# Adding a bias table by TensorE instead of VectorE, a first norm passed on tile by tile, and a new order, in a two-layer transformer kernel

## The chip, the cores and the metric

The program runs on the 8 cores of one Trainium2 chip, four on each die. Every core has the same instructions and its own two of the 16 batches; the cores exchange nothing. A core has TensorE (matmuls, PE in the profile; its weight loads are PEld), VectorE (DVE), ScalarE (ACT), GpSimd (POOL) and SyncE (SP), which here only issues DMAs. The metric is the device time of one execution in microseconds, that of the slowest core.

## The reference

Two layers follow one another. Each normalises `x`, runs an attention and a feed-forward block on the normalised `xn`, and adds both to `x`. The first layer, cut to what matters here:

```python
xn = _layernorm(x)                                  # x: 16 batches, 512 tokens, 128 channels
x = x + _L0_attn_ref(xn, ...) + _L0_ffn_ref(xn, ...)

# _L0_attn_ref, 16 heads of 8 channels
xn = _layernorm(x, ln_gamma, ln_beta)               # x is the xn of above: a norm of a norm
q, k, v = proj(Wq) / math.sqrt(DH), proj(Wk), proj(Wv)
scores = jnp.einsum('bhid,bhjd->bhij', q, k)
scores = scores + rel[:, jnp.clip(i[:, None] - i[None, :], 0, 128)]   # the bias
attn = jax.nn.softmax(jnp.where(causal, scores, -jnp.inf))
y = x0 + jnp.einsum('bhij,bhjd->bhid', attn, v)... @ Wo.T

# _L0_ffn_ref: x + mla_attention(rmsnorm(x)) (16 heads, rope, causal), then x + moe(rmsnorm(x)), 4 experts
# second layer: an attention over 16 heads without mask (_L1_attn_ref), and 32 experts, 8 for each token
```

## The kernel before

Each core holds its two batches, b = 0 and 1. The work is cut into items: `("st", 0, 3, 1, 0, 2)` is a score tile of batch 0. One list, `ORDER`, holds all 668 items; it is spelled out by the letters of `TURNS`, a capital for batch 1, each letter taking the next item of one of five streams per batch (the chain of projections and norms, the experts' second matmuls, row maxima, score tiles, values). Every engine runs through the same `ORDER` in program order and does its own part of each item, so the list sets the order on all five queues at once. Semaphores tie the engines together.

Attention comes in six units per batch, a unit being 8 heads of one of the three attentions. `UNITS` has them as (attention, half): unit 0 is (0, 0), the first eight heads of the attention with the bias, and unit 3 is (0, 1), its other eight. Within a unit:

- `mx` items (line 562): TensorE computes scores with queries on the partitions, adds bias or mask by small bf16 matmuls with an identity (line 576), and VectorE takes the row maximum (line 1098). `mrow` transposes the maxima, and a DMA puts them as two more rows into the stacked queries `qst`.
- `st` items (line 589): TensorE computes the transposed scores, minus the maxima, of two heads in two PSUM banks. In the bias attention VectorE adds `biasT` in PSUM (line 1115) and signals `biased`, then ScalarE takes the exponential into `probs` (line 923). There are 12 such items per unit, three steps of four, and 16 adds: the steps hold one, two and one blocks of keys, and a block is biased over 256 columns per head, the last one over 128. An add over two heads is thus one of 512 or 256 elements.
- `pv` items (line 615) multiply `probs` by the values, `fin` items (line 702) transpose and divide.

PSUM has three pairs of banks for `mx`, `st` and the other paired items, taken in turn, one bank for single items (`free3`) and two for sums. TensorE claims a pair when its users of before have freed it.

The front: `ln` takes the statistics of `x` on VectorE, then GpSimd computes the factors of the three norms that follow one another (`rstd_x`, `rstd_za`, `rstd`) as powers of sums. `xn` normalises on VectorE in four token tiles (line 1043) and lets `above_far` prepare the bias table (line 1052), which GpSimd masks (line 1327). ScalarE scales `xn` to `za` and `zb` (line 832), four tiles each; `zT` transposes both and ScalarE writes `zaT` and `zbT` (lines 861, 862); `qk0` projects queries and keys from `zaT` (lines 643, 644). Their bf16 parts go through DRAM into the stacks `qst` and `kst`. `latln`, `latn` and `latT` are the norm of the latent of the second attention. In the second layer `moe1` and `glu` compute an expert's hidden values, `comb` weights them, `down1` sums the experts in one bank, and `y1` transposes the sum (line 755), which VectorE adds to `xt` (line 1186).

Of the kernel before, what the change touches and what calls it, by code (L numbers as in the profile page):

```python
# [13 lines left out]
ALU = mybir.AluOpType  # L14
ACT = mybir.ActivationFunctionType
# [59 lines left out]
def value_items(u):  # L75
# [19 lines left out]
    "cCcccCcccCccCCmCmCcmcmcmmmmmcMMMmCmCCMMCMmMMmmCMsmmMssMsmmmMMsMpMmMpsmMmsmsMMpmspMspMsMCsMppSSSSpSPs"  # L95
    "SPsmPmsmpsmPssSSpmpSSSPspSPmsPmsmMpsmsPMsMpSmpmSSpSMmmPSmSPMsMPsMPssMpsSmspmSmpSMSPMSpSmMPsmPMssPsmp"
    "MssMpMpSSpMMcSScmmPMMPmSScSMMmSPScMSPPSSMcssPPccpsMsdcdssPdcCcppsssdCcspdpsscCdCppMCcpdSCcdccSScCSDS"
    "SPPSSPCDcSSCcDPccCccDcCDcSPScPPDCPCDCDCCCCccmccCdCCmcCcCccccccccccCdccddccccmdCdmmmdccccCccmmdcccccm"
    "CcCcmmdcmcmcddCccccCcmdmMMcdccCMdcmMccccMCdcCMMcddMMCMcDCCmCDmmCCCCCCmDDmMmDCCCCCCCCMsDDsMCsDMspMsCC"
    "CCCCCCmspDsMspsCmMpmsmDsmDpmspsmspsmCCCCCCCMspDCMSpSmSDMSPmSPSMSDCpMSPSMSPSmCCCCCCCCPSPMmSSMPSMSPMss"  # L100
    "PMMsspMsMDsCMpsMspssPpMssppssspspSSSpSSPSSPpSPSSPcSPSPSScPPSSDDPPCCC"
# [33 lines left out]
TILES = positions(["st"])  # L135

MASKED_TILES = {item: n for n, item in enumerate(i for i in TILES if UNITS[i[2]][0] == 1)}
BIASED = {item: n for n, item in enumerate(i for i in TILES if UNITS[i[2]][0] == 0)}
# [63 lines left out]
EVENTS = ["x_in", "out_done", "stats", "rstd_x", "rstd_za", "rstd", "xn", "za", "zb", "lat", "hi", "mid", "rest",  # L202
# [66 lines left out]
def layers_kernel(nc, x, out, w0, w1, w1k, w2, m0_up, m0_down, m0_b2, m0_gate, m1_gate_w, m1_up_w, m1_down_w,  # L269
# [5 lines left out]
    with ctx:  # L275
# [242 lines left out]
        def _(pe):  # L518
# [20 lines left out]
            def transposes(dst, src, n=TT, width=128):  # L539
                for t in range(n):  # L540
                    mm = nc.tensor.transpose(dst[0:width, t * 128:(t + 1) * 128], src[:, t, :], ident[:])  # L541
                return mm
# [38 lines left out]
            def scores_t(item):  # L581
# [4 lines left out]
                for kt, c in steps_of(a)[s]:  # L586
                    q0 = first_query(a, kt)
                    for i in range(2):
# [4 lines left out]
                                              start=True, stop=True)  # L593
# [34 lines left out]
            for item in ORDER:  # L628
                kind, b = item[0], item[1]
                m, e = mem[b], ev[b]  # L630
                if kind == "zT":
                    r = claim(item)
                    pe.wait_ge(e["za"], 1)
                    transposes(PS[:, r, :], m.za)
                    pe.wait_ge(e["zb"], 1)
                    transposes(PS[:, r + 1, :], m.zb).then_inc(sem["full"], 1)
                    if b == 0:
                        warm(WARMING[1])
                elif kind == "qk0":
                    r = claim(item)  # L640
                    freed(pe, ("zT", b))
# [4 lines left out]
                elif kind == "v0":  # L646
                    r = claim(item)
                    pe.wait_ge(sem["w1_in"], 32)
# [40 lines left out]
                elif kind == "st":  # L689
                    u = item[2]  # L690
                    if item[3:] == (0, 0, 0):
                        pe.wait_ge(e[f"nmax{u % 2}"], (u // 2 + 1) * LOADED_MAX)
                        if u == 0:
                            pe.wait_ge(sem["ones"], 16 * 4)
                    scores_t(item)
# [61 lines left out]
                elif kind == "hT":  # L757
                    r = claim(item)
                    pe.wait_ge(e["xn"], 2)
# [54 lines left out]
        def _(act):  # L814
# [33 lines left out]
            for item in ORDER:  # L848
# [665 lines left out]
```

## Time and profile before

| | us |
|---|---|
| median of 3 runs (lowest, highest) | 496.9 (496.26, 498.23) |
| the profiled execution | 498.56 |
| its span on the slowest core, core 6 | 496.7 |
| spans of the 8 cores | 487.9 to 496.7 |

| engine | busy us | share of the span | instructions |
|---|---|---|---|
| TensorE, matmuls | 434.6 | 88% | 3074 |
| TensorE, weight loads | 190.1 | 38% | 3082 |
| VectorE | 327.4 | 66% | 585 |
| ScalarE | 264.4 | 53% | 386 |
| GpSimd | 140.6 | 28% | 230 |

The page shows the slowest core. Busy times hold every recorded instruction from its start to its end; matmuls are pipelined, and their ends are modelled. The granted clock of TensorE is a share of full speed: 1.00 is 2.4 GHz, 0.50 is 1.2 GHz, and a value in between is a mean over a stretch. A releaser in a wait is inferred from semaphores.

### The profile page before, as it was taken

How to read it: one execution, taken by the hardware profiler on the slowest of the kernel's cores; microseconds unless marked ns; L12 is line 12 of the kernel's file. 1: busy time of each engine (PE TensorE's matmuls, PEld its weight loads, DVE VectorE, ACT ScalarE, POOL GpSimd, SP SyncE). 2: the span in 40 equal slices, each digit the busy share in tenths (PEclk: the TensorE clock that was granted, in tenths of full speed). 3: DMA queues.
4: the chain of work that ended last, by engine and by line, in shares of the span. 5: the costliest groups of instructions: out<-in, count | busy, mean ns of one | idle time of the engine just before them, and what ended most of it. 6: DMA issues, size and time to landing. Idle time of an engine off the chain costs nothing.

```text
span 496.7 us, 8461 instructions; the slowest of 8 cores (487.9 to 496.7 us)
## 1 busy us (share of the span) xinstructions
PE 434.6 (88%) x3074; PEld 190.1 (38%) x3082; DVE 327.4 (66%) x585; ACT 264.4 (53%) x386; POOL 140.6 (28%) x230
## 2 busy tenths in 40 slices
PE   3767957788999999999999879999979999999992
PEld 2544633343444444445354444334323323222131
DVE  3578899878888874444774357779847586667032
ACT  1665332358877674553654325321212788888971
POOL 4548550002344430020232243373403313030011
PEclk9879666669999999999999959999979999999995
DMA  7657539720603000000000624555421200000000
GB/s 199 226 155 216 169 102 249 276 65 1 129 5 65 4 3 0 2 0 3 1 0 32 175 49 126 177 183 113 135 62 64 63 24 0 3 3 1 2 21 22
DMA packets 30513, 38.82 MB, mean 78 GB/s; under 512 B 3516, under 2 KB 24896, under 8 KB 29568
## 3 DMA queue, kind: packets, MB, share of 16 engines
q1 hardware_dynamic: 29416, 37.76, 27.1%
q10 hardware_dynamic: 1056, 0.52, 0.4%
q8 instruction: 25, 0.41, 0.4%
q14 instruction: 16, 0.13, 0.1%
HBM read 27.98 MB, written 10.09 MB: 77 GB/s over the span
## 4 chain that ended last, share of the span: by engine, by line
PE 50%; DVE 7%; ACT 5%; issue 4%; POOL 3%; DMA 2%; SPq 1%; POOLq 0%; DVEq 0%; ACTq 0%
PE PS L615 8%; PE PS L810 6%; PE PS L799 5%; PE PS L589 5%; PE PS L800 5%; PE PS L735 4%; PE PS L747 4%; PE PS L562 4%; DVE nmax L1098 3%; ACT probs L923 3%; PE PS L546 2%; PE PS L702 1%; PE PS L541 1%; PE PS L768 1%; DMA kst<-scratch_parts 1%
## 5 line engine op out<-in xcount | busy, mean ns | idle before, releaser
L1098 DVE TENSOR_REDUCE nmax<-PS 128x2 f32<-128x1024 f32 (+3 forms) x152 | 171.7, 1162 | 30.7 <-PE PS L562 19.2
L923 ACT ACTIVATE probs<-PS 128x1024 f32<-128x1024 f32 (+1 forms) x160 | 143.0, 941 | 60.9 <-DVE PS L1115 39.6
L562 PE MATMUL PS<-kst,qst 48*128 48x512 bf16 (+3 forms) x384 | 64.6, 357 | 15.5 <-ACT probs L923 5.9
L589 PE MATMUL PS<-qst,kst 50*128 50x512 bf16 (+3 forms) x384 | 57.0, 341 | 9.8 <-ACT probs L923 5.5
L615 PE MATMUL PS<-probs,vb 128*9 128x512 f32 (+3 forms) x512 | 55.1, 514 | 0.7 <-ACT probs L923 0.4
L1307 POOL TENSOR_TENSOR st<-st,const 128x4 f32<-128x4 f32 x38 | 24.2, 642 | 92.9 <-ACT zb L936 50.4
L1414 POOL TENSOR_SCALAR_AFFINE_SELECT probs<-probs 128x256 f32<-128x256 f32 x64 | 25.0, 407 | 83.2 <-ACT probs L923 82.6
L1115 DVE TENSOR_TENSOR PS<-PS,biasT 128x512 f32<-128x512 f32 x64 | 37.2, 625 | 15.1 <-PE PS L589 14.0
L562 PEld LDWEIGHTS PS<-kst,qst 48*128 48x128 bf16 x384 | 19.8, 97 | 61.2 <-issue 22.2
L589 PEld LDWEIGHTS PS<-qst,kst 50*128 50x128 bf16 x384 | 15.7, 96 | 59.3 <-ACT probs L923 24.8
L1431 POOL TENSOR_TENSOR t<-t,biasT 128x512 f32<-128x512 f32 x22 | 28.1, 1278 | 31.0 <-DVE t L1276 30.8
L799 PE MATMUL PS<-zaT,gw 128*128 128x512 f32 x64 | 34.6, 623 | 0.2 <-DVE nmax L1098 0.2
L1006 ACT ACTIVATE t<-PS 128x512 f32<-128x512 f32 x24 | 14.3, 597 | 37.3 <-PE PS L800 35.2
L735 PE MATMUL PS<-zaT,up 128*128 128x512 f32 x64 | 33.3, 602 | 0.3
L800 PE MATMUL PS<-zaT,uw 128*128 128x512 f32 x64 | 33.6, 607 | 0.0
L1431 POOL TENSOR_TENSOR rq<-rq,biasT 128x512 f32<-128x512 f32 x10 | 12.7, 1269 | 66.1 <-DVE rq L1276 66.1
L1276 DVE TENSOR_TENSOR t<-t,PS 128x512 f32<-128x512 f32 x24 | 16.4, 685 | 12.5 <-ACT t L1006 11.7
L615 PE MATMUL PS<-probs,va 128*9 128x512 f32 (+3 forms) x256 | 24.2, 492 | 0.3 <-ACT probs L923 0.3
L810 PE MATMUL PS<-t,dw 128*128 128x512 f32 x44 | 23.5, 628 | 0.0
L576 PE MATMUL PS<-identb,biasR 64*128 64x64 bf16 x448 | 18.9, 201 | 0.0
L1006 ACT ACTIVATE rq<-PS 128x512 f32<-128x512 f32 x10 | 6.0, 597 | 23.7 <-PE PS L800 23.7
L800 PEld LDWEIGHTS PS<-zaT,uw 128*128 128x128 f32 x64 | 12.5, 195 | 15.9 <-issue 15.9
(252 smaller groups left out, 612.5 us busy)
## 6 DMA issues: line engine op xcount, KB each, us to landing
biasT<-scratch_weights SPq DMA_DIRECT2D x64, 128.0 KB, 3.1
qst<-scratch_parts SPq DMA_DIRECT2D x24, 192.0 KB, 3.6
kst<-scratch_parts SPq DMA_DIRECT2D x24, 192.0 KB, 4.6
biasT<-in_rel_t SPq DMA_DIRECT2D x2, 1024.0 KB, 10.2
scratch_parts<-q SPq DMA_DIRECT2D x5, 384.0 KB, 3.6
scratch_parts<-k SPq DMA_DIRECT2D x5, 384.0 KB, 2.6
scratch_parts<-q SPq DMA_DIRECT2D x5, 256.0 KB, 2.5
scratch_parts<-k SPq DMA_DIRECT2D x5, 256.0 KB, 2.7
```

The lines of the kernel that those rows point to most:

```text
L562: mm = nc.tensor.matmul(PS[:, place + i, c - keys:c], stack_of(m.qst, i)[:, s, hl // 2, qt * 128:(qt + 1) * 128], stack_of(m.kst, i)[:, s, ...
L589: mm = nc.tensor.matmul(PS[:, ring + i, c:c + T - q0], stack_of(m.kst, i, ROWS + MAX_PARTS)[:, u % 2, hl // 2, kt * 128:(kt + 1) * 128], s ...
L615: mm = nc.tensor.matmul(PVT[32 * j:32 * j + DH + 1, q0:T], v[:, kt, 8 * hf + 4 * g + j, :], probs[:, tile, j % 2, c:c + T - q0], start=(kt ...
L735: nc.tensor.matmul(PS[:, r + i, :], up0[:, 2 * n + i, :], m.z2T, start=True, stop=False)
L799: nc.tensor.matmul(PS[:, r, :], gw, m.hT, start=True, stop=True)
L800: nc.tensor.matmul(PS[:, r + 1, :], uw, m.hT, start=True, stop=True).then_inc(sem["full"], 1)
L810: nc.tensor.matmul(ACC, lhs, m.hid1[p % HIDDEN], start=(n == HT), stop=(n == HT - 1))\
L923: act.activation(probs[:, n % 4, :, 0:w], PS[:, r:r + 2, 0:w], ACT.Exp, scale=1.0 if a == 0 else RSQ8).then_inc(free, 2)
L1098: dve.tensor_reduce(m.nmax[:, s, qt].rearrange("p (n i) -> p i n", i=2) [:, :, heads[0] // 2:heads[-1] // 2 + 1], PS[:, place:place + 2, 0 ...
L1115: last = dve.tensor_tensor(PS[:, r:r + 2, c:c + w], PS[:, r:r + 2, c:c + w], biasT[:, h:h + 2, 0:w], ALU.add)
L1414: last = pool.affine_select(tile[:, :, c:c + 128], tile[:, :, c:c + 128], [[0, 2], [1, 128]], ALU.is_ge, 0.0, base=0, channel_multiplier=-1)
L1431: pool.tensor_tensor(hidden, hidden, weights[:, place], ALU.mult).then_inc(e["weighted"], 1)
```

## The change

Four things are changed, here in the order of the work.

1. The first norm. VectorE computes, with the statistics, what stands under the second and third power, and GpSimd is left with three powers. Each of the four tiles of `xn`, `za` and `zb` has a signal of its own, so ScalarE's scalings and TensorE's transposes take them one by one. ScalarE writes `zaT` when the first four transposes are done (`zaT`), the projections wait for `zaT` alone (`half_freed`), and only `v0` waits for `zbT`. In `qk0` ScalarE copies the query's remainder when it is there, before that of the key.
2. The bias. In unit 0 of both batches the score matmul leaves its sum open, and TensorE adds the table itself: for each block of keys and each of two heads an fp32 matmul with the identity as the weights and 256 or 128 columns of `biasT`. VectorE has no part in these items, and ScalarE waits for TensorE alone. Unit 3 keeps VectorE's add.
3. A new `TURNS`, which changes the order of all items from the first on.
4. `step_for` goes, and the counts of the semaphore `xn` follow.

```diff
 TURNS = (
-    "cCcccCccCccCCmCmCcmcmcmmmmmcMMMmCmCCMMCMmMMmmCMsmMmssMsmmmMMsMpMmMpsmMmsmsMMpmspMspMsMCsMppSSSSpSPs"
...
+    "cccCccCccCCcCcCcmmCcmmmmcmmMmcMmMCmMCMCMCmmCMmmmsMmssMMMspmpCmmsmMMsMssspMMmpsMMpmsMMsMmppSSSmSPmSPM"
...
+BIAS_ON_TENSOR = ((0, 0), (1, 0))
+def bias_by(item):
+    if item[0] != "st" or UNITS[item[2]][0]:
+        return None
+    return "tensor" if item[1:3] in BIAS_ON_TENSOR else "vector"
...
-BIASED = {item: n for n, item in enumerate(i for i in TILES if UNITS[i[2]][0] == 0)}
+BIASED = {item: n for n, item in enumerate(i for i in TILES if bias_by(i) == "vector")}
...
+        def half_freed(engine, key):
+            slot, uses = PLACES[key]
+            engine.wait_ge(sem[f"free{slot}"], 2 * uses + 1)
...
 # TensorE, scores_t
-                                              start=True, stop=True)
+                                              start=True, stop=bias_by(item) != "tensor")
+                    if bias_by(item) == "tensor":
+                        w = min(256, T - q0)
+                        for i in range(2):
+                            mm = nc.tensor.matmul(PS[:, ring + i, c:c + w], ident[:],
+                                                  biasT[:, 8 * hf + hl + i, 0:w], start=False, stop=True)
...
 # TensorE, zT, qk0, v0, st
-                    pe.wait_ge(e["za"], 1)
-                    transposes(PS[:, r, :], m.za)
-                    pe.wait_ge(e["zb"], 1)
-                    transposes(PS[:, r + 1, :], m.zb).then_inc(sem["full"], 1)
+                    transposes(PS[:, r, :], m.za, given=e["za"]).then_inc(e["zaT"], 1)
+                    transposes(PS[:, r + 1, :], m.zb, given=e["zb"]).then_inc(sem["full"], 1)
...
-                    freed(pe, ("zT", b))
+                    half_freed(pe, ("zT", b))
...
+                    freed(pe, ("zT", b))
...
+                        if bias_by(item) == "tensor":
+                            pe.wait_ge(sem["bias_exp"], UNITS[u][1] + 1)
...
 # ScalarE, xn, zT, qk0, st
-                    act.wait_ge(e["xn"], 1)
-                    by_token(m.za, m.xn, m.S[4]).then_inc(e["za"], 1)
+                    by_token(m.za, m.xn, m.S[4], e["za"], e["xn"])
                     act.wait_ge(e["rstd"], 1)
-                    by_token(m.zb, m.xn, m.S[2]).then_inc(e["zb"], 1)
+                    by_token(m.zb, m.xn, m.S[2], e["zb"])
...
-                    r, free = full(item)
+                    r, free = place_of(item)
+                    act.wait_ge(e["zaT"], 1)
                     act.activation(m.zaT, PS[:, r, :], ACT.Identity, scale=gamma, bias=beta).then_inc(free, 1)
+                    full(item)
...
+                    half_freed(act, item)
+                    act.activation(q_parts[:, 1, :], m.rq, ACT.Copy).then_inc(e["mid"], 1)
                     freed(act, item)
-                    act.activation(q_parts[:, 1, :], m.rq, ACT.Copy).then_inc(e["mid"], 1)
...
-                    if a == 0:
+                    if bias_by(item) == "vector":
                         act.wait_ge(sem["biased"], BIASED[item] + 1)
...
 # VectorE, ln, xn, st
                     statistics(m, e, m.xt)
+                    dve.wait_ge(e["stats"], 1)
+                    dve.wait_ge(sem["built"], 2)
+                    S, variance = m.S, m.mv[:, :, 1]
+                    step(dve.tensor_scalar(S[1], variance, 1e-5, None, ALU.add))
+                    step(dve.reciprocal(S[2], S[1]))
+                    step(dve.tensor_tensor(S[3], S[2], variance, ALU.mult))
+                    dve.tensor_scalar(S[4], S[3], 1e-5, None, ALU.add)
+                    dve.tensor_scalar(S[1], S[3], 1e-6, None, ALU.add).then_inc(e["variance"], 1)
...
-                    normalise(m, m.xn, m.xt, m.S[0]).then_inc(e["xn"], 1)
+                    normalise(m, m.xn, m.xt, m.S[0], e["xn"])
...
-                elif kind == "st" and UNITS[item[2]][0] == 0:
+                elif bias_by(item) == "vector":
...
 # GpSimd, ln
-                    step_for(e["rstd_x"], sum_power(S[0], mv[:, :, 1], 1e-5, -0.5))
-                    step(pool.tensor_tensor(S[2], S[0], S[0], ALU.mult))
-                    step(pool.tensor_tensor(S[3], S[2], mv[:, :, 1], ALU.mult))
-                    sum_power(S[4], S[3], 1e-5, -0.5).then_inc(e["rstd_za"], 1)
-                    sum_power(S[2], S[3], 1e-6, -0.5).then_inc(e["rstd"], 1)
+                    sum_power(S[0], mv[:, :, 1], 1e-5, -0.5).then_inc(e["rstd_x"], 1)
+                    pool.wait_ge(e["variance"], 1)
+                    power(S[4], S[4], -0.5).then_inc(e["rstd_za"], 1)
+                    power(S[2], S[1], -0.5).then_inc(e["rstd"], 1)
```

Of the new order three places are spoken of below. At the start it has `ln`, `xn`, `zT` of batch 0, `ln` of batch 1, `qk0`, `v0` of batch 0, `xn` of batch 1, where it had both `ln`, `xn`, `zT`, `qk0` of batch 0, `xn` of batch 1, `v0` of batch 0; and `qk0` of batch 1 now precedes `latn` and `q1hi` of batch 0. The last score tile of unit 0 of batch 1 is item 126 instead of 125, counted from 0. Between `y1` of batch 0 and `down1` of the shared expert of batch 1, which followed one another on TensorE, now stand `moe1` 0 and 1 of batch 1 and two `mx` items.

## Rows read from the trace of the kernel before

**Rows 1.** Windows, core 6: engines' busy us and instructions, clock, DMA share, GB/s.

```profile
66.10:80.00 13.90, 9.65 (x118) 4.97 (x122) 13.67 (x18) 5.58 (x7) 3.53 (x3) 0.50 0.65 158
...
66.10:122.00 55.90, 43.68 (x488) 19.69 (x490) 48.07 (x68) 26.93 (x35) 6.61 (x11) 0.70 0.52 154
36.00:66.10 30.10, 23.44 (x312) 15.23 (x311) 26.27 (x37) 11.69 (x19) 21.13 (x21) 0.83 0.59 170
122.00:177.00 55.00, 50.75 (x784) 24.34 (x780) 46.48 (x63) 43.44 (x67) 21.89 (x53) 1.00 0.22 46
177.00:270.00 93.00, 92.35 (x525) 42.01 (x524) 52.47 (x133) 48.24 (x77) 12.36 (x30) 1.00 0.00 1
```

**Rows 2.** Waits from 66 to 122 us: total us, times, longest.

```profile
ACT probs L923 <- DVE PS L1115: 17.6, 10, 4.3
```

**Rows 3.** Groups by line and form: busy us, mean ns of one, idle before.

```profile
L1098 DVE TENSOR_REDUCE nmax<-PS 128x2 f32<-128x1024 f32 x96 | 114.7, 1219 | 24.2 <-PE PS L562 19.2 <-PE PS L576 3.9 <-PE PS L589 0.7
...
L1115 DVE TENSOR_TENSOR PS<-PS,biasT 128x512 f32<-128x512 f32 x48 | 32.1, 692 | 15.1 <-PE PS L589 14.0 <-PE PS L546 1.0
...
L1115 DVE TENSOR_TENSOR PS<-PS,biasT 128x256 f32<-128x256 f32 x16 | 6.8, 422 | 0.0
```

**Rows 4.** Timeline of TensorE near 198 us: start us, us, instruction.

```profile
198.10 1.02 PE L747 MATMUL PS<-rq,down 128*128 128x512 f32 x2
198.96 1.02 PE L747 MATMUL PS<-rk,down 128*128 128x512 f32 x2
```

**Rows 5.** The chain that ended last: start us, us, four matmuls over 128 columns.

```profile
220.49 0.89 PE PS L546 x8
```

**Rows 6.** Timeline of the front, all engines; after "<-" what released it.

```profile
9.06 1.04 POOL L1307 TENSOR_TENSOR st<-st,const 128x4 f32<-128x4 f32 x1
...
10.73 2.54 POOL L1307 TENSOR_TENSOR st<-st,const 128x4 f32<-128x4 f32 x4
12.11 1.28 ACT L832 ACTIVATE za<-xn,st 128x128 f32<-128x128 f32 x4 [8.77 <-POOL st L1307]
...
15.54 1.49 PE L624 MATMUL PS<-ident 128*128 128x128 f32 x6
15.79 0.78 ACT L861 ACTIVATE zaT<-PS,col 128x512 f32<-128x512 f32 x1 [1.20 <-PE PS L541]
...
17.20 1.56 PE L643 MATMUL PS<-zaT,W 128*128 128x512 f32 x2 [0.16 <-ACT zbT L862]
...
19.09 1.10 POOL L1327 TENSOR_SCALAR_AFFINE_SELECT biasT<-biasT 128x1024 f32<-128x1024 f32 x1
...
21.57 1.11 DVE L1043 TENSOR_SCALAR xn<-xt,mv,st 128x128 f32<-128x128 f32 x4
...
29.73 2.05 PE L643 MATMUL PS<-zaT,W 128*128 128x512 f32 x2 [3.81 <-issue]
...
30.78 1.92 DVE L1043 TENSOR_SCALAR za<-za,mv,st 128x64 f32<-128x64 f32 x4 [0.23 <-POOL st L1307]
...
36.07 0.39 PE L562 MATMUL PS<-kst,qst 48*128 48x512 bf16 x2
```

**Rows 7.** Timeline of SyncE's DMA issues.

```profile
36.23 4.57 SPq L433 DMA_DIRECT2D scratch_parts<-probs  x6
...
47.85 3.65 SPq L433 DMA_DIRECT2D scratch_parts<-k  x3
```

**Rows 8.** Timeline of VectorE (first line) and TensorE near 360 us.

```profile
357.75 5.90 DVE L1098 TENSOR_REDUCE nmax<-PS 128x2 f32<-128x1024 f32 x5
...
360.47 0.66 PE L755 MATMUL PS<-ident,t 128*128 128x128 f32 x4
364.30 2.07 PE L810 MATMUL PS<-t,shared 128*128 128x512 f32 x2 [3.17 <-DVE xt L1186]
```

**Rows 9.** Windows of core 6, columns as in rows 1.

```profile
365.00:370.00 5.00, 5.00 (x10) 1.56 (x8) 0.00 (x0) 0.18 (x1) 0.00 (x0) 0.53 0.02 3
```

**Rows 10.** Windows of core 1, columns as in rows 1.

```profile
300.00:360.00 60.00, 55.91 (x170) 21.73 (x169) 48.12 (x79) 16.42 (x26) 26.73 (x26) 1.00 0.58 157
```

More of the change, by code:

```diff
@@ L94 @@
 TURNS = (
[L95 to L101, printed above, removed]
+    "cccCccCccCCcCcCcmmCcmmmmcmmMmcMmMCmMCMCMCmmCMmmmsMmssMMMspmpCmmsmMMsMssspMMmpsMMpmsMMsMmppSSSmSPmSPM"
+    "SsspmMPsspsSmspSPmSpmSPSPmSMmspsmmPssspsMSpSSpmPMSMmPSMPSmsmpsPmsspMsMsMpSPmSpSSMPmSmsPSpMsPMsMpPsmM"
+    "sMspMpMSSpMcmSScMmPmmSPMcSMmSSMPcSSPMSPMScPsPcPMssdccsCdssppMspsCcddspcCcsCddssCppSSCpccSSdpdCcPccSS"
+    "cSPDCcScDPSccSCcDcDcCPPPcSSDPcPCCCCDDDCCcCmCcccmCCCdcCcCcccccccCccdccmccdCdcmmCCcccdCCdcccccccdccmmd"
+    "cCdccmMccdMmcMdcccccMcMdccdmMcmdcmcccdCcmcMddmmMcCCCCCmMDCCDCMCMCDmCmDCmMMDCCCCCCCCCmsDDsmsDmMCCCCCC"
+    "CCmsCpsDMspsmspsMspmsDmMpDssmpMpssCCCCCCCmCspDmSMpSMDSMSPSMPSmMDSmPSpSmSPSmCCCCCCCCCSPPmSMSPSMSPsMMs"
+    "PMsMpsPsMspsMspsMspsMpspMspssDsSpSpSCSSPpSPSSPScPSSPSPSScPPSSDDPPCCC"
 )
@@ L199 @@
 NEAR = [[(0, 0)], [(1, 0), (0, 1)], [(2, 0), (1, 1)], [(3, 0), (2, 1)]]
-EVENTS = ["x_in", "out_done", "stats", "rstd_x", "rstd_za", "rstd", "xn", "za", "zb", "lat", "hi", "mid", "rest",
+EVENTS = ["x_in", "out_done", "stats", "variance", "zaT", "rstd_x", "rstd_za", "rstd", "xn", "za", "zb", "lat", "hi", "mid", "rest",
           "parts0", "parts", "scr_w", "stk0", "stk1", "nmax0", "nmax1", "nmax_parts", "roped", "acc", "ssq", "z2",
@@ L537, in claim_acc, with transposes @@
                     pe.wait_ge(sem["acc_free"], ACCS[key])
-            def transposes(dst, src, n=TT, width=128):
+            def transposes(dst, src, n=TT, width=128, given=None):
                 for t in range(n):
+                    if given is not None:
+                        pe.wait_ge(given, t + 1)
                     mm = nc.tensor.transpose(dst[0:width, t * 128:(t + 1) * 128], src[:, t, :], ident[:])
@@ L758, in _ @@
                     r = claim(item)
-                    pe.wait_ge(e["xn"], 2)
+                    pe.wait_ge(e["xn"], TT + 1)
                     transposes(PS[:, r, :], m.xn).then_inc(sem["full"], 1)
@@ L828, in bank_of, with by_token @@
                 return PS[:, place, :], free
-            def by_token(dst, src, scale):
+            def by_token(dst, src, scale, each=None, given=None):
                 for t in range(TT):
+                    if given is not None:
+                        act.wait_ge(given, t + 1)
                     last = act.activation(dst[:, t, :], src[:, t, :], ACT.Copy, scale=scale[:, t:t + 1])
+                    if each is not None:
+                        last.then_inc(each, 1)
                 return last
@@ L1039, in statistics, with normalise @@
                 last.then_inc(e["stats"], 1)
-            def normalise(m, dst, src, rstd):
+            def normalise(m, dst, src, rstd, each=None):
                 for t in range(TT):
@@ L1044, in normalise @@
                                              ALU.subtract, ALU.mult)
+                    if each is not None:
+                        last.then_inc(each, 1)
                 return last
@@ L1193, in _ @@
                     normalise(m, m.xn, m.xt, m.S[0]).then_inc(e["xn"], 1)
-                    dve.wait_ge(e["xn"], 2)
+                    dve.wait_ge(e["xn"], TT + 1)
                     step(dve.tensor_scalar(m.zb[:], m.xn[:], 8.0, -8.0, ALU.min, ALU.max))
@@ L1377, in _ @@
                 elif kind == "v1":
-                    pool.wait_ge(e["xn"], 1)
+                    pool.wait_ge(e["xn"], TT)
                     pool.tensor_tensor(m.xt[:], m.xt[:], m.xn[:], ALU.add).then_inc(e["acc"], 1)
```

3 lines of the change are left out of this document (removed).

## The prediction

> **What bounds the kernel now.** I read the stretches first, since the busy share of the whole span (TensorE 88%) mixes stages with different limits. [rows 1] cuts the span at its stages. From 36.0 to 66.1 us VectorE is busy 26.3 of 30.1 us: it takes the row maxima, and no score tile can start before the first maxima are back. From 66.1 to 122 us the score tiles of the first eight heads run in both batches. VectorE is busy 48.1 of 55.9 us there, and the granted clock of TensorE is 0.70, a mixture of its two levels, 1.2 and 2.4 GHz. From 122 to 177 us no engine is full. From 177 to 270 us TensorE is: 92.4 of 93 us at 1.00.
>
> Then the waits of the second stretch: a long one on the path of the scores is ScalarE's exponentials waiting for VectorE's bias add, 17.6 us in ten waits [rows 2]. That add is what the change moves. So the score stretch is paced by VectorE today, and the time after 177 us by TensorE.
>
> How full is TensorE between 66.1 and 122 us? Busy 43.7 us at a clock of 0.70 is 30.6 us at full clock. Even that reads too high, since a record holds the tail of its pipeline: the two passes of an fp32 matmul over 512 columns are on record for 1.02 us, but the next one starts 0.86 us after them [rows 4]. So a pass takes 0.43 us of the engine and is recorded as 1.02 - 0.43 = 0.59. The Trainium skill, in "Trainium Kernel Development and Optimization", section "Performance Expectations", has this as a rule: matmul busy time is a bad measure of how near the limit one is, because matmuls are pipelined. The trace agrees (0.59 against 0.43 us). Whoever took the 43.7 us at its face would add the new 24 us, get 68 us for a stretch of 56, and forecast a kernel 12 us slower.
>
> **The bias adds.** Of the 64 adds of line 1115 half belong to the first eight heads: 24 of 512 elements at 0.692 us and 8 of 256 at 0.422 us [rows 3], 16.6 + 3.4 = 20.0 us that leave VectorE, nearly all of them between 66.1 and 122 us. TensorE gets for them 24 pairs of matmuls over 256 columns and 8 pairs over 128. The trace has no fp32 matmul of 256 columns; half of the 0.86 us of a 512 one is 0.43 us. Four matmuls over 128 columns take 0.89 us [rows 5], 0.22 each. The sum is 48 x 0.43 + 16 x 0.22 = 24.2 us at full clock, twice that at 1.2 GHz. The weight loads of the identity run beside the matmul ahead of them, as those in [rows 4] do.
>
> What the stretch then takes. VectorE is left with 48.1 - 20.0 = 28 us, or a little more, and is no longer its bound. TensorE has 30.6 + 24.2 = 54.8 us. From 177 us on it reaches a busy share of 99%, where fp32 matmuls also fill it with the same score and value tiles among them, and the other engines are at about half, as they would be here. I take that row: 55.3 us. The stretch begins at the low clock, because TensorE waits for the maxima just before it, and I add 2 us for that (some 4 us of work at half speed; the clock is 0.50 from 66.1 to 80 us, [rows 1]). That is 57.3 against 55.9 us: **+1.4 us**. Lower end: without the tails in its own 30.6 us (a quarter, as 0.43 to 0.59) it is 23 + 24.2, at 99% and with the 2 us 49.7 us: -6.2. Upper end: the 92% of 122 to 177 us and 4 us for the clock, 63.6 us: +7.7.
>
> A score tile's new wait for the table (`bias_exp`) costs nothing, since GpSimd has made this half of it by 20.2 us [rows 6]; behind it all later row-max tiles would be queued. SyncE's wait in `combT` now asks for 32 adds fewer and stays far behind the last one.
>
> **VectorE ahead.** Counted in the two orders, 49 row-max tiles stand before the last score tile of the first eight heads today and 51 after. Two reductions at 1.22 us [rows 3] are 2.4 us of VectorE's work that leave the stretch from 122 to 177 us, where it is busy 46.5 of 55 us, the most of the engines behind TensorE. One score tile fewer is done by then. I take **-2.0**, ends 0 and -4.
>
> **The first norm** [rows 6]. GpSimd makes one power (9.06 us, 1.04 us long), then two products and two adds between it and the next two powers. VectorE now makes these products and adds while GpSimd still waits for the constants. The second power then ends at 10.1 + 1.04 = 11.2 us, and ScalarE's first scaling starts 0.9 us earlier than 12.11. `zaT` no longer waits for the second transposes, only for the two scalings ahead of it in ScalarE's queue: 11.2 + 2 x 1.28 = 13.8 us instead of 15.79. The first projection no longer waits for `zbT`, but the warming matmuls stand before it (1.49 us): about 15.5 instead of 17.20 us.
>
> How much of these 1.7 us reaches the first row maximum? The second batch's norm now comes after the copy of the table and after `parts0`, some 2 us later on VectorE than its 21.57 us today. But its tiles pass one by one and its projection waits for `zaT` alone: 23.6 + 0.4 + 2.6 + 0.8 = 27.4 us instead of 29.73. The row-max tiles stand behind `latT`, whose input VectorE normalises in 1.92 us, and the new order puts that after the second batch's `qk0`. From 27.4 us: the projection, 3.7 us at the low clock and 1.7 at the full one, 2.0 for copy and residuals, 1.9, and 1.2 for `latT`: 36.2 or 34.2 us against 36.07 today. I take **-1.0**, ends 0 and -1.9. VectorE's five small operations per batch, at 0.2 us each, fall into its idle time before 10 and near 17 us; without that cover each batch would cost 1 us.
>
> Two more queues are moved past. GpSimd makes the table's first half before the second batch's norm factors instead of after, so these are ready at about 20 us; VectorE asks for them at 21.6 or later. SyncE issues the six stores of the second batch's `qk0`, 4.57 us long and until 40.8 us [rows 7], ahead of the first batch's `q1hi`; the stacks that read `q1hi` wait for `k1hi` (47.85 us) anyway. Were that cover gone, it would cost the 4.6 us.
>
> **The new order elsewhere.** One stall of today stands on TensorE's path: between `y1` of batch 0 and the shared expert's `down1` of batch 1 it idles 3.17 us for VectorE, which has five reductions (5.90 us) ahead of its add to `xt` [rows 8]. Then the clock falls: 0.53 from 365 to 370 us [rows 9], some 2.9 us more for three fp32 matmuls. In the new order two steps of `moe1` of batch 1 (four fp32 matmuls, 3.4 us) and two row-max tiles stand in between, and the idle time is covered. On core 1 that stage loses 4.1 of 60 us with the clock at 1.00 [rows 10], so the second part is not lost on each core. I take the mean of 3.2 and 6.1: **-4.6**, ends 0 (another stall in its place) and -6.1.
>
> **Sum.** +1.4 - 2.0 - 1.0 - 4.6 = -6.2 us. The profiled execution took 498.6 us (span 496.7) and becomes 492.4; the median of the runs, 496.9, becomes 490.7 us.
>
> **The rivals.**
>
> *The clock does not come up in time (slower).* Row-max tiles queue behind the adds, TensorE still idles for the maxima of the next heads, and the adds of batch 0 run at 1.2 GHz. Their 12.1 us then become 24.2, 10.1 more than the 2 us allowed: 500.8 us. It decides from 8.7 us of extra time on (6.2 gained, and half a per cent). For it: the clock of 0.50 in the first quarter and 0.70 in the whole stretch. Against it: with the adds TensorE would be busy nearly all of the time, and it was busy nearly all of 122 to 177 us at 1.00. The Trainium skill, "TensorE: Matmul & The Clock Gate", Part 1, has activity release the throttle and idleness bring it back; by that rule the added matmuls lift the clock, and the 1.00 of the fuller stretches agrees.
>
> *TensorE has the room (faster by more).* If the tails of the other matmuls are as large as the fp32 ones, the stretch takes 49.7 us, 7.6 less than in my sum: 483.1 us.
>
> *One bound for another (no change).* VectorE's 56 us become TensorE's 57, the earlier norm ends behind `latT` and the second batch's projection, and a new stall takes the place of the one at 361 us: +1.4 - 2.0 = -0.6, 496.3 us. That the norm part does nothing of what it says is in this one.
>
> **How the numbers follow.** The sum's case has a chance of 0.38 (its own range 487 to 494), TensorE's room 0.12, no change 0.22, the clock 0.28. The first two are faster by over 0.5% (2.5 us, about what a measurement of this kernel can tell from no change): 0.50; same 0.22; slower 0.28. The range reaches from the room case to the clock case, 482 to 501; beyond it lie the ends of the unknown costs added up.
>
> **What would show it.** Right: no bias add on VectorE before the last heads; a granted clock above 0.9 from some 72 us on, and TensorE busy over 95% between 66 and 122 us; exponentials that wait for TensorE and no longer for VectorE; `zaT` near 13.8 us and the first row-max tile before 36 us; no idle time of 3 us before the shared `down1` near 360 us. Wrong: a clock of 0.5 to 0.7 where the adds run, reductions that wait for TensorE by the 10 us, or a new idle time of TensorE over 3 us between 122 and 400 us.

## The result and the profile after

The changed kernel takes 513.0 us (median; 511.8 to 524.2) against 497.6 us for the kernel before on the same chip: a ratio of 1.034, 95% interval 1.028 to 1.039, so about 17 us slower. The forecast was 490.7 us, in a range of 482 to 501. Ratios here are taken from undisturbed runs alone, so they need not equal the quotient of two medians.

The page of the changed kernel is that of its slowest core, core 4 (span 515.7 us). First its engines and the groups that answer to [rows 3]: busy us, mean ns of one, then the idle time before them and what ended it.

```profile
PE 469.9 (91%) x3203; PEld 211.8 (41%) x3210; DVE 313.9 (61%) x563; ACT 265.9 (52%) x386; POOL 137.1 (27%) x222
...
L1136 DVE TENSOR_REDUCE nmax<-PS 128x2 f32<-128x1024 f32 (+3 forms) x152 | 171.7, 1163 | 71.4 <-PE PS L591 53.7
L951 ACT ACTIVATE probs<-PS 128x1024 f32<-128x1024 f32 (+1 forms) x160 | 144.6, 939 | 84.3 <-PE PS L612 33.6
...
L612 PE MATMUL PS<-biasT,ident 128*128 128x256 f32 (+1 forms) x128 | 39.5, 439 | 0.0
...
L612 PEld LDWEIGHTS PS<-biasT,ident 128*128 128x128 f32 x128 | 24.1, 222 | 8.0 <-issue 5.1
L1153 DVE TENSOR_TENSOR PS<-PS,biasT 128x512 f32<-128x512 f32 (+1 forms) x32 | 18.6, 625 | 13.7 <-PE PS L604 13.7
```

L1136 is the row maximum (L1098 before), L951 the exponential, L604 the transposed score tile, L612 the new add, L1153 the adds that stay on VectorE. There are 64 new matmuls (two records each). The exponentials now wait for them, and the row maxima wait for TensorE's row-max tiles (L591).

From here on core 6, whose rows of before are known. Its stretches, columns as in [rows 1]:

```profile
36.00:66.10 30.10, 26.70 (x293) 15.78 (x293) 22.77 (x25) 9.53 (x14) 16.37 (x19) 0.61 0.51 132
66.10:80.00 13.90, 12.67 (x111) 7.27 (x106) 7.67 (x8) 4.33 (x5) 5.63 (x5) 0.61 0.54 139
66.10:122.00 55.90, 53.65 (x532) 30.94 (x526) 30.64 (x36) 21.68 (x27) 6.05 (x6) 0.90 0.51 154
122.00:177.00 55.00, 49.65 (x636) 23.61 (x628) 35.10 (x48) 37.95 (x50) 17.49 (x45) 1.00 0.21 45
```

And the waits of the stretch of [rows 2], 66 to 122 us:

```profile
ACT probs L951 <- PE PS L612: 25.7, 16, 3.0
DVE nmax L1136 <- PE PS L591: 23.8, 10, 5.5
```

From 66.1 to 122 us TensorE is busy 53.7 of 55.9 us (43.7 before) and VectorE 30.6 (48.1 before): the bound has gone over from VectorE to TensorE, as the sum had it. But the stretch is longer: the last of the new adds starts at 138.8 us. The first `up` matmul, which stands behind the score stretch of these heads, starts at 200.5 us on core 6 against 184.0 before, and at 199.3 against 180.7 on core 1: the whole loss is made ahead of it. From there to the last `y1` the changed kernel is faster, 293.7 against 299.9 us on core 6 and 294.1 against 295.8 on core 1.

### The profile page after: what moved, and what is told of

Read it like the earlier page. It is cut to its first block and busy times, and to the rows that moved or that the text cites. A ratio compares the mean times of both kernels' runs of the same rounds, so it can differ in the third digit from the quotient of the medians.

```text
span 515.7 us, 8648 instructions; the slowest of 8 cores (505.2 to 515.7 us)
## 1 busy us (share of the span) xinstructions
PE 469.9 (91%) x3203; PEld 211.8 (41%) x3210; DVE 313.9 (61%) x563; ACT 265.9 (52%) x386; POOL 137.1 (27%) x222
## 5 line engine op out<-in xcount | busy, mean ns | idle before, releaser
L1136 DVE TENSOR_REDUCE nmax<-PS 128x2 f32<-128x1024 f32 (+3 forms) x152 | 171.7, 1163 | 71.4 <-PE PS L591 53.7
L951 ACT ACTIVATE probs<-PS 128x1024 f32<-128x1024 f32 (+1 forms) x160 | 144.6, 939 | 84.3 <-PE PS L612 33.6
L604 PE MATMUL PS<-qst,kst 50*128 50x512 bf16 (+3 forms) x384 | 59.0, 342 | 5.0 <-ACT probs L951 2.2
L635 PE MATMUL PS<-probs,vb 128*9 128x512 f32 (+3 forms) x512 | 57.4, 534 | 0.7 <-POOL probs L1446 0.2
L604 PEld LDWEIGHTS PS<-qst,kst 50*128 50x128 bf16 x384 | 16.2, 94 | 59.9 <-issue 24.8
L577 PEld LDWEIGHTS PS<-kst,qst 48*128 48x128 bf16 x384 | 19.5, 96 | 50.5 <-issue 23.6
L612 PE MATMUL PS<-biasT,ident 128*128 128x256 f32 (+1 forms) x128 | 39.5, 439 | 0.0
L612 PEld LDWEIGHTS PS<-biasT,ident 128*128 128x128 f32 x128 | 24.1, 222 | 8.0 <-issue 5.1
L1153 DVE TENSOR_TENSOR PS<-PS,biasT 128x512 f32<-128x512 f32 (+1 forms) x32 | 18.6, 625 | 13.7 <-PE PS L604 13.7
L1463 POOL TENSOR_TENSOR rq<-rq,biasT 128x512 f32<-128x512 f32 x10 | 12.7, 1269 | 51.2 <-DVE rq L1314 51.2
L1314 DVE TENSOR_TENSOR t<-t,PS 128x512 f32<-128x512 f32 x24 | 16.4, 686 | 13.7 <-ACT t L1034 12.8
L635 PE MATMUL PS<-probs,va 128*9 128x512 f32 (+3 forms) x256 | 23.0, 467 | 1.3 <-ACT probs L951 1.3
L1218 DVE TENSOR_SCALAR zbT<-PS,col 128x512 f32<-128x512 f32 x8 | 6.0, 751 | 24.6 <-PE PS L757 19.6
```

The source lines that it names most:

```text
L577: mm = nc.tensor.matmul(PS[:, place + i, c - keys:c], stack_of(m.qst, i)[:, s, hl // 2, qt * 128:(qt + 1) * 128], stack_of(m.kst, i)[:, s, ...
L604: mm = nc.tensor.matmul(PS[:, ring + i, c:c + T - q0], stack_of(m.kst, i, ROWS + MAX_PARTS)[:, u % 2, hl // 2, kt * 128:(kt + 1) * 128], s ...
L612: mm = nc.tensor.matmul(PS[:, ring + i, c:c + w], ident[:], biasT[:, 8 * hf + hl + i, 0:w], start=False, stop=True)
L635: mm = nc.tensor.matmul(PVT[32 * j:32 * j + DH + 1, q0:T], v[:, kt, 8 * hf + 4 * g + j, :], probs[:, tile, j % 2, c:c + T - q0], start=(kt ...
L951: act.activation(probs[:, n % 4, :, 0:w], PS[:, r:r + 2, 0:w], ACT.Exp, scale=1.0 if a == 0 else RSQ8).then_inc(free, 2)
L1136: dve.tensor_reduce(m.nmax[:, s, qt].rearrange("p (n i) -> p i n", i=2) [:, :, heads[0] // 2:heads[-1] // 2 + 1], PS[:, place:place + 2, 0 ...
```

## The experiments

The change has three parts: the adds on TensorE, the norm tile by tile, and the order. They were taken apart, and then the adds were made cheap and the order cut in two. All ratios are to the kernel before; the us are the ratio on 497.7 us. "Row max", "up" and "last y1" are starts on core 6 of the first row-max tile, the first `up` matmul and the last `y1`. They are single readings of one execution: `up` on core 1 of the same execution lies up to 4 us off, and 4 to 8 us in e1, e6 and e9.

| run | adds of heads 0 to 7 | norm | order | ratio (95%) | us | row max | up | last y1 |
|---|---|---|---|---|---|---|---|---|
| before | VectorE | old | old | 1 | 0 | 36.1 | 184.0 | 483.9 |
| changed | fp32 | new | new | 1.034 (1.028 to 1.039) | +16.8 | 36.5 | 200.5 | 494.2 |
| e1_no_adds | VectorE | new | new | 1.029 (1.022 to 1.035) | +14.2 | 35.4 | 198.7 | 494.0 |
| e2_adds_only | fp32 | old | old | 1.028 (1.019 to 1.037) | +14.0 | 34.4 | 198.7 | 500.6 |
| e4_norm_only | VectorE | new | old | 0.995 (0.990 to 0.999) | -2.7 | 32.2 | 181.8 | 480.3 |
| e5_order_only | VectorE | old | new | 1.024 (1.013 to 1.035) | +11.9 | 37.7 | 199.9 | 497.2 |
| e8b_old_order | fp32 | new | old | 1.018 (1.012 to 1.025) | +9.2 | 32.5 | 194.6 | 492.9 |
| e7_bf16_adds | bf16 | new | new | 1.008 (1.004 to 1.013) | +4.1 | 36.3 | 189.2 | 485.4 |
| e9_old_bf16 | bf16 | new | old | 0.989 (0.983 to 0.995) | -5.4 | 32.3 | 175.9 | 470.4 |
| e6_half_columns | fp32, half of the table left out | new | new | 1.026 (1.016 to 1.037) | +13.0 | 37.1 | 197.1 | 492.1 |
| h3_new100_old | bf16 | new | 100 steps new, then old | 1.004 (1.002 to 1.007) | +2.2 | 36.2 | 186.8 | 485.1 |
| h1_old100_new | bf16 | new | 100 steps old, then new | 0.986 (0.980 to 0.991) | -7.1 | 32.4 | 180.6 | 475.3 |
| h2_old240_new | bf16 | new | 240 steps old, then new | 0.979 (0.974 to 0.984) | -10.5 | 33.3 | 175.7 | 469.7 |

**One part at a time.** The changed kernel without the adds on TensorE:

```diff
-BIAS_ON_TENSOR = ((0, 0), (1, 0))
+BIAS_ON_TENSOR = ()
```

> The changed kernel with all bias adds back on VectorE; its norm and its order stay. Theory A (the fp32 adds on TensorE are the loss: in the trace of after a pair over 256 columns takes 1.06 us at full clock and not 0.86, and the stretch of the adds runs from 68.7 to 138 us): the 15 us go away, 490 to 499 us, and the first expert matmul of layer one starts near 181 to 185 us on a fast core instead of 199. Theory B (the new order is the loss, since it was laid out for another balance of the engines): it stays at 508 to 516 us.

The kernel before with the adds on TensorE alone, the diff's lines in `scores_t` and the wait for `bias_exp`:

```diff
-                                              start=True, stop=True)
+                                              start=True, stop=bias_by(item) != "tensor")
+                    if bias_by(item) == "tensor":
+                        w = min(256, T - q0)
+                        for i in range(2):
+                            mm = nc.tensor.matmul(PS[:, ring + i, c:c + w], ident[:],
+                                                  biasT[:, 8 * hf + hl + i, 0:w], start=False, stop=True)
```

> The kernel before with the fp32 adds of unit 0 on TensorE; its norm and its order are the old ones. Theory A: 511 to 520 us, and the stretch of the adds takes about 70 us as in after. Theory B: 494 to 500 us.

The kernel before with the new norm alone, the rest of the diff left out but for its order:

```diff
-BIAS_ON_TENSOR = ((0, 0), (1, 0))
+BIAS_ON_TENSOR = ()
...
-TURNS = (
+TURNS = (
+    "cCcccCcccCccCCmCmCcmcmcmmmmmcMMMmCmCCMMCMmMMmmCMsmmMssMsmmmMMsMpMmMpsmMmsmsMMpmspMspMsMCsMppSSSSpSPs"
...
```

> The kernel before with the norm passed on tile by tile alone; adds on VectorE, old order. My step of the prediction (the norm brings 0 to 1.9 us) gives 495 to 498 us and a first zaT near 13 us. Theory C (the earlier front moves a low clock into the row maxima and loses there): 500 us or more.

The kernel before with nothing but the new `TURNS`:

```diff
-    "cCcccCcccCccCCmCmCcmcmcmmmmmcMMMmCmCCMMCMmMMmmCMsmmMssMsmmmMMsMpMmMpsmMmsmsMMpmspMspMsMCsMppSSSSpSPs"
+    "cccCccCccCCcCcCcmmCcmmmmcmmMmcMmMMCmMCMCMCmmCMmmmsMmssMMMspmpCmmsmMMsMssspMMmpsMMpmsMMsMmppSSSmSPmSPM"
...
```

> The kernel before with the new order alone; adds on VectorE, old norm. Theory A with the step on the stall near 360 us (4.6 us) gives 491 to 497 us, with no idle time of 3 us before the shared expert's sum of batch 1. Theory B gives 506 us or more.

The adds alone cost 14.0 us, the order alone 11.9, both with the norm 16.8; the norm alone gains 2.7. So there are two losses of nearly the same size, each enough by itself, and they don't add up: neither theory was right alone. They share the stretch ahead of 200 us. With the norm in place, how much is put down to which depends on what is taken first: the adds 11.9 us (0.995 to 1.018) and then the order 7.7 (to 1.034), or the order 16.9 us (0.995 to 1.029) and then the adds 2.6 (to 1.034, inside the intervals).

**The price of the adds.** TensorE of the changed kernel at full clock (start us, us, instruction), a pair of adds over 256 and one over 128 columns, each with the instruction behind it:

```profile
102.05 0.73 PEld L612 LDWEIGHTS PS<-biasT,ident 128*128 128x128 f32 x4
102.05 1.13 PE L612 MATMUL PS<-biasT,ident 128*128 128x256 f32 x4
103.11 0.10 PEld L577 LDWEIGHTS PS<-kst,qst 48*128 48x128 bf16 x2 [0.33 <-issue]
...
94.22 0.71 PE L612 MATMUL PS<-biasT,ident 128*128 128x128 f32 x4
94.86 0.12 PEld L635 LDWEIGHTS PS<-probs,va 128*9 128x9 f32 x8
```

A pair over 256 columns occupies TensorE for 103.11 - 102.05 = 1.06 us, not 0.86, and one over 128 columns for 0.64, not 0.44. With 24 and 8 of them that is 25.4 + 5.1 = 30.6 us, not 24.2.

The single records of the first pair show where the 0.20 us are. A pair has four passes, two for each matmul; they start at 102.05, 102.37, 102.59 and 102.80 us, and the next instruction at 103.11. A pass over 256 columns is half of one over 512, 0.215 us. So the loads in the middle of the pair are hidden, but 0.10 us more pass behind the first pass, and 0.10 us before the bf16 instruction that follows the last. Another 0.10 us, which the 1.06 do not hold, lie ahead of a pair: at full clock a row-max tile starts as soon as 0.05 us after a score tile over 128 columns, an fp32 pair not before 0.16.

Two experiments change the price of the adds. The first makes the same adds in bf16, in quarters, from the copy of the table that the row-max tiles use:

```diff
-                        for i in range(2):
-                            mm = nc.tensor.matmul(PS[:, ring + i, c:c + w], ident[:],
-                                                  biasT[:, 8 * hf + hl + i, 0:w], start=False, stop=True)
+                        for half in range(2):
+                            for i in range(2):
+                                rows = slice(64 * i, 64 * i + 64)
+                                mm = nc.tensor.matmul(PS[64 * half:64 * half + 64, ring + i, c:c + w],
+                                                      identb[rows, 64 * i:64 * i + 64],
+                                                      biasR[rows, 4 * hf + hl // 2, half, 0:w],
+                                                      start=False, stop=True, tile_position=(64 * i, 64 * half))
```

> The changed kernel (new order, new norm) with its adds in bf16: four matmuls over 64 rows from the bf16 copy of the same table that the row-max tiles already use, in place of two fp32 ones; same result for this table. It leaves TensorE the adds and takes away most of their time. Theory 1 (with the adds on TensorE, their fp32 time paces the stretch from 66 to 140 us, whatever the order): most of the 14 to 16 us comes back, 490 to 499 us. Theory 2 (the new order loses by its own, as it did with the adds on VectorE, where it cost 12 to 14 us): 507 to 514 us.

The same in the old order, with `TURNS` of the kernel before:

> Old order, new norm, and the adds on TensorE in bf16 as in the run of the new order with bf16 adds. Theory 1 (the fp32 adds pace the stretch): 20 us of VectorE's work are gone at a small price to TensorE, so as fast as or faster than the kernel with the new norm alone (496.6): 488 to 497 us. Theory 3 (VectorE's adds were no bound to begin with, TensorE at a low clock is): no gain over that kernel, or a loss with the number of matmuls: 496 to 504 us.

And the fp32 adds in the old order, the changed kernel with `TURNS` of the kernel before. Its first four runs spread from 510 to 523 us and gave no ratio; the table has the second set:

> The changed kernel with the order of the kernel before: fp32 adds on TensorE and the new norm. Theory 1 (the fp32 adds pace the stretch): 508 to 515 us, the adds alone in the old order (514.3) less the 2.7 us of the norm. Theory 2 (the new order is a loss of 12 to 14 us that comes on top, or takes the place, of that of the adds): well under the changed kernel, 498 to 505 us, if it is the order that counts once both are there.

> Once more the changed kernel with the old order (fp32 adds, new norm), whose first timing was not clear. If TensorE's fp32 time sets the stretch whatever the order: 508 to 515 us, within 0.7% of the changed kernel's ratio of 1.034. If the old order helps here as it does with bf16 adds (some 8 us): 503 to 507 us.

A bf16 pair over 256 columns takes 0.23 us in the run with the old order, and one over 128 columns 0.18:

```profile
98.52 0.30 PE L614 MATMUL PS<-biasR,identb 64*64 64x256 bf16 x4
98.75 0.10 PEld L604 LDWEIGHTS PS<-qst,kst 50*128 50x128 bf16 x2
...
98.91 0.25 PE L614 MATMUL PS<-biasR,identb 64*64 64x128 bf16 x4
99.09 0.10 PEld L604 LDWEIGHTS PS<-qst,kst 50*128 50x128 bf16 x2
```

That is 24 x 0.83 + 8 x 0.46 = 23.6 us less of TensorE. In the old order 14.6 us of it come back (1.018 to 0.989), and `up` starts 18.7 us earlier on core 6; in the new order 12.7 us (1.034 to 1.008), `up` 11.3 earlier. So with fp32 adds TensorE's time is the price, as the first theory had it. But with bf16 adds in the new order the time, 1.008 or some 502 us, lies between what the two theories gave: the new order is slower than the old one by 9.5 us with bf16 adds and by 7.7 with fp32: the second theory has its part too.

The last one halves the columns of the fp32 adds, so that half of the bias table is left out:

```diff
-biasT[:, 8 * hf + hl + i, 0:w]
+biasT[:, 8 * hf + hl + i, 0:w // 2]
```

> The changed kernel with fp32 adds over half of the columns, 128 or 64 in place of 256 or 128: half of the bias table is left out, so a part of the result is not computed. The count of matmuls and of weight loads stays. Theory 1 with a price by the columns: about half of the loss comes back, 503 to 508 us. Theory 1 with a price by the weight loads of the fp32 identity: little comes back, 508 to 513 us. Theory 2 (the order): 511 to 515 us.

Its TensorE at full clock, a pair over 128 and one over 64 columns:

```profile
99.06 0.71 PE L612 MATMUL PS<-biasT,ident 128*128 128x128 f32 x4
99.70 0.10 PEld L604 LDWEIGHTS PS<-qst,kst 50*128 50x128 bf16 x2
...
99.87 0.52 PEld L612 LDWEIGHTS PS<-biasT,ident 128*128 128x128 f32 x4
99.87 0.66 PE L612 MATMUL PS<-biasT,ident 128*128 128x64 f32 x4
...
100.45 0.10 PEld L577 LDWEIGHTS PS<-kst,qst 48*128 48x128 bf16 x2
```

From 256 to 128 columns a pair loses 0.42 us, from 128 to 64 only 0.06: below 128 columns something else than the columns sets it. In both pairs the loads of the identity start 0.11 us apart, and behind the first the passes do too. The 24 x 0.42 + 8 x 0.06 = 10.6 us taken from TensorE gave back 3.4 us of the start of `up` on core 6; by ratio 3.8 us, inside the intervals.

**Where the new order loses.** The old order's first 100 or 240 of 668 steps were put ahead of the new order's rest, or the reverse, all with the new norm and bf16 adds. Only `TURNS` differs: the first 100 or 240 letters of one string, then the letters of the other that they have not used up, in its order.

> New norm and bf16 adds on TensorE; the order is the old one for its first 100 steps of 668 (the first norm, the projections, the row maxima and scores up to about 95 us), the new one for the rest. Theory S (the new order loses between 62 and 95 us: TensorE, at half clock, does scores, probs times V and batch 1's v ahead of row-max tiles, and VectorE, the bound there, waits for it): about the time of the old order throughout with these adds, 490 to 498 us. Rival R (it loses through the whole score stretch, up to 140 us): 500 to 505 us, like the new order throughout.

> As the run before, with the old order for the first 240 steps (to about 180 us, the whole score stretch of the units with a bias table) and the new one after. Theory S and rival R alike: the loss of the new order is all ahead of 180 us, and after it the new order saves 2 to 6 us at the stall behind y1 of batch 0, so 487 to 495 us, the fastest of all. If the gain between 300 and 372 us in the changed kernel was only work that the lost time ahead had let finish: 494 to 499 us, as with the old order throughout.

> New norm and bf16 adds; the new order for the first 100 steps, the old one for the rest. Theory S: the loss is there, 500 to 508 us. Rival R: a part of it only, 496 to 500 us.

The new first 100 steps cost 7.6 us against the old ones (0.989 to 1.004) and delay `up` by 10.9. The new steps 100 to 240 cost 3.4 us more (0.979 to 0.986, intervals that overlap; `up` 4.9 us later), so rival R has a smaller part. Taken from the other end, the old first 100 steps give back 11.1 us of the new order's time (1.008 to 0.986), the old first 240 steps 14.6 (to 0.979). The run of the new 100 steps, 499.7 us, missed theory S's 500 to 508 by little and lies in rival R's range; the run of the old 100 steps, 491.9, lies in that of theory S.

The traces show two places in these steps. At the front, `latn` of batch 0 now stands on VectorE behind the residuals of batch 1's `qk0`. Timelines of the changed kernel and of the norm alone:

```profile
9.18 1.28 ACT L855 ACTIVATE za<-xn,st 128x128 f32<-128x128 f32 x4 [5.86 <-POOL st L1340]
...
11.78 0.78 ACT L887 ACTIVATE zaT<-PS,col 128x512 f32<-128x512 f32 x1 [0.16 <-PE PS L556]
...
12.94 1.02 PE L661 MATMUL PS<-zaT,W 128*128 128x512 f32 x2
...
29.64 0.69 DVE L1109 SCALAR_TENSOR_TENSOR rq<-PS,probs 128x512 f32<-128x512 f32 x1 [2.87 <-ACT probs L895]
...
30.84 3.65 DVE L1071 TENSOR_SCALAR za<-za,mv,st 128x64 f32<-128x64 f32 x4
...
31.07 1.15 POOL L1383 TENSOR_TENSOR probs<-rq,probs 128x512 bf16<-128x512 f32 x1 [2.87 <-ACT probs L898]
...
32.18 1.16 POOL L1383 TENSOR_TENSOR probs<-rk,probs 128x512 bf16<-128x512 f32 x1
...
33.29 1.16 POOL L1406 TENSOR_TENSOR rq<-rq,q 128x512 f32<-128x512 f32 x1
...
34.55 1.97 PE L679 MATMUL PS<-ident,za 128*64 128x128 f32 x8 [3.66 <-DVE za L1071]
...
36.45 0.61 PE L577 MATMUL PS<-kst,qst 48*128 48x512 bf16 x2
```

```profile
26.61 1.26 POOL L1402 TENSOR_TENSOR rq<-t 128x512 f32<-128x512 f32 x1
26.68 1.92 DVE L1071 TENSOR_SCALAR za<-za,mv,st 128x64 f32<-128x64 f32 x4 [0.23 <-POOL st L1340]
...
32.15 0.61 PE L577 MATMUL PS<-kst,qst 48*128 48x512 bf16 x2 [1.92 <-issue]
```

The norm is done early in both, but with the new order `latn` starts at 30.84 us instead of 26.68, TensorE waits 3.66 us for it, and the first row-max tile comes at 36.45 instead of 32.15. The four operations of `latn` also take 3.65 us instead of 1.92. Those that run beside a tensor operation of GpSimd take as long as it does: three of the four in the changed kernel, one with the norm alone (shortest, median and longest in ns):

```profile
L1071 DVE TENSOR_SCALAR za<-za,mv,st x4: 304/1192/1208, 30.8 to 33.3; 128x64 f32<-128x64 f32 x4
```

```profile
L1071 DVE TENSOR_SCALAR za<-za,mv,st x4: 303/304/1248, 26.7 to 28.3; 128x64 f32<-128x64 f32 x4
```

The new order has put `latn` beside GpSimd's work on batch 1's `qk0` (L1383) and batch 0's `q1hi` (L1406). The second place is 62 to 94 us. VectorE's waits for row-max tiles there, in this order: before, new order with bf16 adds, old order with them, old 100 steps, new 100 steps (line numbers shift by one between the runs):

```profile
DVE nmax L1098 <- PE PS L576: 2.2, 2, 1.4
```

```profile
DVE nmax L1140 <- PE PS L591: 13.9, 5, 4.0
```

```profile
DVE nmax L1140 <- PE PS L591: 4.5, 5, 1.6
```

```profile
DVE nmax L1139 <- PE PS L590: 5.0, 5, 1.9
```

```profile
DVE nmax L1139 <- PE PS L590: 13.9, 5, 4.0
```

What VectorE waits for, in the new order with bf16 adds (TensorE's other work left out):

```profile
70.54 2.09 DVE L1140 TENSOR_REDUCE nmax<-PS 128x2 f32<-128x1024 f32 x2
...
72.20 0.61 PE L604 MATMUL PS<-qst,kst 50*128 50x512 bf16 x2 [1.12 <-ACT probs L955]
...
75.19 2.95 DVE L1140 TENSOR_REDUCE nmax<-PS 128x2 f32<-128x768 f32 x3 [2.56 <-PE PS L591]
...
77.73 1.90 PE L639 MATMUL PS<-probs,va 128*9 128x512 f32 x8
...
80.31 1.53 PE L639 MATMUL PS<-probs,va 128*9 128x384 f32 x16
80.49 1.23 DVE L1140 TENSOR_REDUCE nmax<-PS 128x4 f32<-128x1024 f32 x1 [1.91 <-PE PS L591]
81.77 0.93 PE L561 MATMUL PS<-W1k,rk 64*128 64x128 f32 x6
```

Score tiles (L604), probabilities times V (L639) and batch 1's `v1` (L561), which the old order has 27 steps later, stand between the row-max tiles, at the low clock, while VectorE has nothing. The old order keeps VectorE fed: 4.5 to 5.0 us of such waits against 13.9 (8.1 to 8.9 against 16.0 counted from 36 us on). With fp32 adds it is 7.3 against 13.1 from 62 to 94 us. So theory S holds for most of the loss: it is made in the first 100 steps. That these waits are its cause is read from the traces and was not tried by itself. Nor was the clock held apart: with bf16 adds it is 0.50 or 0.51 from 50 to 80 us in both orders, but 0.74 from 80 to 94 us in the new one and 0.88 in the old.

## Why the prediction was wrong

**What bounds the kernel.** The shift of the bound was right: TensorE is busy 96% of 66.1 to 122 us (forecast 99%), the exponentials wait for TensorE, and VectorE has 30.6 us of work (forecast 28 or more).

**The bias adds: mis-sized, +1.4 us forecast with an upper end of +7.7, some 11.9 measured** (1.018 with the adds against 0.995 without, old order and new norm, by the intervals some 4 us either way; `up` 12.8 us later). The step that failed is "the weight loads of the identity run beside the matmul ahead of them, as those in [rows 4] do". Those rows stand in a stream of fp32 matmuls; inside a pair the loads are hidden too, but each pair stands between bf16 instructions, and 0.20 us at its start and its end are not explained by the columns. That makes 30.6 us of 24.2, and 6.4 of the 10.5 us that were missing. The Trainium skill, "TensorE: Matmul & The Clock Gate", Part 2, section "Back-to-back issue gap", says that the spacing in a stream of loads and matmuls is set by both; the 1.06 us agree. The 2 us for the low clock were a little short: in the old order the clock is 0.95 over the stretch, so a tenth of it, 5.6 us, ran at half speed, which is 2.8 us of work.

```profile
66.10:122.00 55.90, 53.79 (x537) 30.64 (x532) 30.60 (x38) 23.96 (x30) 4.65 (x10) 0.95 0.49 147
```

TensorE's 96% in that row (the fp32 adds in the old order) in place of 99% is another 1.7. That leaves 1.6 us; the 0.10 us ahead of each of the 32 pairs, up to 3.3 us, can hold them. In the new order the same adds come out at 2.6 us, near the forecast 1.4. That is luck: the 1.06 us of a pair were read there, and the small price comes from the order's own loss, which the sum did not have. Why the two losses hide each other was not taken apart.

**VectorE ahead, -2.0: right in its place, wrong in the sum.** From the closing transposes of batch 1's second group of these heads, the last of them, to `up` it is 184.0 - 130.5 = 53.5 us before and 200.5 - 148.9 = 51.6 in the changed kernel. But the tiles were paid for ahead of it, where the sum gave them no cost.

**The first norm, -1.0: right in its mechanism, but not passed on.** `zaT` starts at 11.78 us (forecast 13.8) and the first projection at 12.94 (15.5). Alone the part brings the first row-max tile to 32.15 us (36.07 before, 34.4 in the run with the adds alone) and gains 2.7 us. In the changed kernel that tile starts at 36.45, just outside the forecast 34.2 to 36.2: the step had the row's place behind batch 1's `qk0`, and `latn` even starts at 30.84 us (31.1 to 33.1 by its sum), but it then takes 3.65 us, not 1.92, beside GpSimd's operations. With the order already new, the norm brings nothing (1.024 without it, 1.029 with it, inside the intervals).

**The new order elsewhere, -4.6: the stall was right, the rest was missed.** The 3.2 us stall of TensorE for `xt` stands on core 6 in every run whose later steps follow the old order (e2, e4, e8b, e9, h3) and in none where they follow the new one (the changed kernel, e1, e5, e6, e7, h1, h2). Behind it the clock stays up; windows 360 to 380 us of the kernel before and of the changed one:

```profile
360.00:380.00 20.00, 16.83 (x50) 6.18 (x47) 11.72 (x13) 2.74 (x5) 3.80 (x3) 0.83 0.23 72
```

```profile
360.00:380.00 20.00, 19.34 (x63) 7.09 (x62) 16.57 (x18) 4.17 (x7) 6.32 (x6) 1.00 0.24 70
```

With the new steps from 240 on the ratio falls from 0.989 to 0.979, 5.1 us, though the intervals overlap a little. The step that failed is the upper end of this term, 0: the sum gave the order no price ahead of 200 us. It treated a new order as a list of stalls to be removed, counted the row-max tiles that stand ahead, and never asked what VectorE does while the steps that were moved ahead of them run: 7.7 us with the fp32 adds in place (1.018 to 1.034, the late gain already in it), 16.9 with the new norm and VectorE's adds (0.995 to 1.029), 11.9 alone.

**The rivals.** Of the signs of being wrong, one came in full, "reductions that wait for TensorE by the 10 us" (23.8 us). The cause of the slower rival came in part: from 66.1 to 80 us the clock is 0.61, but over the stretch it rose from 0.70 to 0.90, and from 80 us on it is 1.00, so most adds, 28 of 32 pairs, ran at full clock. The 0.90 leaves a fifth of the stretch, 11.2 us, at half speed: 5.6 us of work, where the sum had 2 and the rival 12.1. The rise agrees with what the Trainium skill, "TensorE: Matmul & The Clock Gate", says in Part 1: activity releases the throttle. TensorE had no room, and the -6.2 us of the sum became +16.8: in this sequence -2.7 for the norm, +11.9 for the adds, +7.7 for the order, each rounded.

## What to carry to other kernels

Work moved to an idle engine is priced by the spacing of a matmul of its own shape between the neighbours that it will have, loads included, not by half of a larger one; and if the table is exact in bf16, the same add costs about a quarter. An order laid out anew is a change of its own: test it alone, and look in it for steps of the other engine that were moved ahead of what the bounding engine eats. Half of a new order can be worth keeping: the old order for the first 240 steps, the new one after, with the new norm and bf16 adds, takes 0.979 (0.974 to 0.984) of the time before, the fastest of all that ran.

## What was not expected of the hardware

At full clock an fp32 load of the 128x128 identity is on record with 0.19 us, but in a pair over 128 or 64 columns the loads start 0.11 us apart. A pair over 64 columns so takes 0.58 us, hardly less than one over 128 (0.64). In the middle of a pair over 256 columns the loads cost nothing, but 0.10 us go ahead of the pair, 0.10 behind its first pass and 0.10 before the next bf16 instruction. A bf16 load of the score tiles is on record with 0.09 us, and the two of a tile run at once (0.10 us for both).

VectorE's normalising operation over 128x64 (`latn`) takes 0.30 us, but 1.19 to 1.25 us beside a tensor operation of GpSimd (1.15 to 1.26 us); it ends 0.05 us after that one, in all four cases of the two runs. What ties the two engines together was not tried.
